# Attention statistics by aggregation on VectorE, with the power of -1/2 on GpSimd

**Profile.** One profiled execution on the slowest core, in us unless ns is written; L12 is line 12 of the kernel. 1 busy time (PEld: TensorE's weight loads), 2 busy tenths in 40 slices (PEclk: granted clock), 3 DMA queues, 4 the chain that ended last, 5 costly groups with the idle time before them and its releaser, 6 DMA issues. The chain is left out here.

```text
span 995.4 us, 19968 instructions
## 1 busy us (share of the span) xinstructions
PE 852.8 (86%) x5560; PEld 764.5 (77%) x5560; DVE 591.5 (59%) x1551; ACT 441.2 (44%) x881; POOL 517.5 (52%) x352
## 2 busy tenths in 40 slices
PE   4899997436999999999538998998379999999993
PEld 4798987425999999999427877997269999999992
DVE  7887664574555555555335564873945555555551
ACT  2435553233555555555213332344335555555551
POOL 2456655004777777877412330110057877777873
PEclk9999998558999999999859999998579999999997
DMA  9644456472444454444342004333824444444443
GB/s 306 225 170 148 170 167 219 152 302 62 71 72 76 79 83 68 76 78 79 45 143 84 1 1 162 114 127 106 301 62 71 82 76 78 80 72 73 80 66 37
DMA packets 80771, 111.12 MB, mean 112 GB/s; under 512 B 15200, under 2 KB 67040, under 8 KB 80160
## 3 DMA queue, kind: packets, MB, share of 16 engines
q0 software_dynamic: 27264, 37.82, 23.4%
q1 hardware_dynamic: 42528, 69.93, 20.2%
q10 hardware_dynamic: 10880, 2.11, 1.2%
HBM read 62.62 MB, written 47.22 MB: 110 GB/s over the span
## 5 line engine op out<-in xcount | busy, mean ns | idle before, releaser
L995 POOL DMA_INDIRECT m_xg<-row_table,m_idx x142 | 161.0, 1134 | 148.7 <-issue 75.5
L1103 DVE TENSOR_TENSOR m_ht_lo<-m_ht,m_ht_hi 128x512 fp32r<-128x512 f32 x142 | 98.4, 693 | 147.6 <-ACT m_ht L1053 147.6
L1052 ACT ACTIVATE m_ht_hi<-bank 128x512 fp32r<-128x512 f32 x142 | 85.1, 599 | 207.1 <-PE bank L1154 205.5
L1002 POOL DMA_INDIRECT out_x<-m_y_sc,m_idx x71 | 115.2, 1623 | 43.0 <-SPq L1025 22.8
L1002 POOL DMA_INDIRECT sum<-m_y_sc,m_idx x71 | 115.4, 1625 | 42.2 <-SPq L1025 19.7
L247 PE MATMUL bank<-w_hi,m_ht_hi 128*128 x568 | 101.9, 301 | 1.5 <-ACT m_ht_hi L1052 1.5
L247 PE MATMUL bank<-w_hi,m_xt_hi 128*128 x284 | 102.2, 441 | 1.1 <-ACT m_xt_hi L1039 1.1
L1087 DVE TENSOR_TENSOR m_h<-bank,m_b 128x512 f32<-128x512 f32 x142 | 97.1, 684 | 5.5 <-PE bank L252 5.5
L1097 DVE TENSOR_TENSOR m_y<-bank,m_b 128x256 f32<-128x256 f32 x142 | 60.3, 425 | 58.3 <-PE bank L252 57.8
L252 PE MATMUL bank<-w_hi,m_ht_lo 128*128 x568 | 90.5, 281 | 0.0
L252 PE MATMUL bank<-w_hi,m_xt_lo 128*128 x284 | 90.2, 399 | 0.0
(11 more groups left out here) (197 smaller groups left out, 1642.2 us busy)
## 6 DMA issues: line engine op xcount, KB each, us to landing
a_stage<-in_w SPq DMA_DIRECT2D x16, 512.0 KB, 4.1
w_low<-a_stage SPq DMA_DIRECT2D x16, 512.0 KB, 2.9
m_w_lo<-w_low SPq DMA_DIRECT2D x4, 2048.0 KB, 15.2
w_lo<-w_low SPq DMA_DIRECT2D x2, 2560.0 KB, 10.0
a_x_sb<-in_x SPq DMA_DIRECT2D x8, 512.0 KB, 9.5
sum<-a_x_sb SPq DMA_DIRECT2D x8, 512.0 KB, 2.9
row_table<-a_rows_sb SPq DMA_DIRECT2D x8, 512.0 KB, 3.7
m_b<-in_b SPq DMA_DIRECT2D x2, 2048.0 KB, 7.3
```

Source lines behind the costliest of these rows:

```text
L995: pool.indirect_dma_start(xg[s % RING][:, :], None, table, bass.IndirectOffsetOnAxis(idx[:, s:s + 1], 0)).then_inc(s_g[s % RING], 16)
L1002: pool.indirect_dma_start(total, bass.IndirectOffsetOnAxis(idx[:, s:s + 1], 0), y_sc[s % RING][:, :], None, compute_op=ALU.add).then_inc(s ...
L1052: act.activation(ht_hi[:, :, :], in_bank, ACT.Gelu).then_inc(f_ghi, 1)
L1103: dve.tensor_tensor(ht_lo[:, :, :], ht[:, :, :], ht_hi[:, :, :].bitcast(F32), ALU.subtract).then_inc(f_glo, 1)
```

**Old kernel.**

| what | value |
|---|---|
| median of 3 runs | 995.35 us (994.76 to 1000.57) |
| the profiled execution | 997.17 us, span 995.4 us |
| PE / DVE / ACT / POOL busy | 852.8 / 591.5 / 441.2 / 517.5 us |
| attention stage | about the first 205 us |
| PE busy, 85 to 160 us | 75.0 of 75.0 us, granted clock 1.00 |
| PE busy, 160 to 205 us | 24.2 of 45.0 us, granted clock 0.81 and 0.52 |

**Task.**

```python
def _layernorm(x, axis=-1, eps=1e-05):
    m = jnp.mean(x, axis=axis, keepdims=True)
    v = jnp.var(x, axis=axis, keepdims=True)
    return (x - m) / jnp.sqrt(v + eps)

# x: (2, 2048, 256) f32
def _L0_attn_a_ref(x, W_qkv, b_qkv, ln_w, ln_b):
    qkv = x @ W_qkv + b_qkv
    q, k, v = jnp.split(qkv, 3, axis=-1)
    scores = jnp.einsum('bid,bjd->bij', q, k) / scale
    scores = scores * _band_mask(T, ATTN_SPAN, x.dtype)[None, :, :]
    out = jnp.einsum('bij,bjd->bid', scores, v)
    return _layer_norm(out, ln_w, ln_b)

x = x + _L0_attn_a_ref(_layernorm(x, axis=-1), ...)
x = x + _L0_ffn_ref(_layernorm(x, axis=-1), ...)
x = x + _L0_attn_b_ref(_layernorm(x, axis=-1), ...)
x = x + _L0_ffn_ref(_layernorm(x, axis=-1), ...)
```

**Change tried.** The chain `moments` is no longer used in the attention stage. VectorE aggregates each tile's statistics with `bn_aggr` into mean and variance, adds the epsilon, and signals GpSimd, which raises to the power of -1/2 in one operation, put behind the two weight passes of its turn. The statistics of x have two places now, by the parity of the group. The front of a group (its normalised rows) moves from the start of the turn to behind the variances and uses the roots of the turn before. The shift of the residual moves behind the output's rows. GpSimd's first two roots stand ahead of its wait for the small weights.

```diff
@@ attention: VectorE
-                def moments_of(lo, hi):
+                def variances(lo, hi):
 
                     steps.wait()
-                    moments(dve, steps, hi - lo, of=st, at=lo)
+                    for i in range(lo, hi):
+                        steps.did(dve.bn_aggr(mean_var[:, i, :], st[:, i, :]))
+                    steps.wait()
+                    dve.tensor_scalar(var_eps[:, lo:hi], mean_var[:, lo:hi, 1], LN_EPS, None, ALU.add).then_inc(s_var, 1)
...
+            def of_x(g):
+                return 3 * GT * (g % 2)
+            def span(g):
+                return (0 if g + 2 < G and g % 2 == 0 else 2 * GT if g == G + 2 else 3 * GT if g == 1 else GT,
+                        GT if g == 0 else 2 * GT if g == 2 else 4 * GT if g + 2 < G and g % 2 else 3 * GT)
...
                 measure_x(0)
-                moments_of(0, GT)
+                variances(0, GT)
+                dve.wait_ge(s_rsq, 1)
                 front(0)
...
                 measure_x(1)
-                moments_of(0, GT)
+                variances(3 * GT, 4 * GT)
...
                 for g in range(G + 3):
-                    if g + 1 < G:
-                        front(g + 1)
                     if g + 2 < G:
                         measure_x(g + 2)
                     if g >= 4:
                         keep_logits(g - 4)
                     if 2 <= g < G + 2:
                         measure_out(g - 2)
...
-                    moments_of(lo, hi)
-                    if g >= 3:
-                        shift_of_residual()
+                    variances(*span(g))
+                    if g + 1 < G:
+                        dve.wait_ge(s_rsq, g + 2)
+                        front(g + 1)
+                    if g >= 2:
+                        dve.wait_ge(s_rsq, g + 3)
                     if 2 <= g < G + 1:
                         out_rows(g - 2)
                     elif g == G + 1:
                         last_rows(g - 2)
+                    if g >= 3:
+                        shift_of_residual()
@@ attention: GpSimd
-                pool.wait_ge(s_b, 16 * 6)
+                pool.memset(minus_half[:, :], -0.5).then_inc(s_power, 1)
+                pool.wait_ge(s_power, 1)
+
+                def roots(n, lo, hi):
+                    pool.wait_ge(s_var, n + 1)
+                    pool.tensor_tensor(rsq[:, lo:hi], var_eps[:, lo:hi], minus_half[:, lo:hi], ALU.pow).then_inc(s_rsq, 1)
...
-                for g in range(G + 1):
+                roots(0, 0, GT)
+                roots(1, 3 * GT, 4 * GT)
+                pool.wait_ge(s_b, 16 * 6)
+                for g in range(G + 3):
                     if g < G:
                         add_bias(g)
                     if 1 <= g <= EXPERTS:
                         left_of_weights(g - 1)
-                    if g >= 2:
+                    roots(g + 2, *span(g))
+                    if 2 <= g <= G:
                         residual(g - 2)
```

More of the change, by code:

```diff
@@ L279, in attention @@
             zeros = sb("zeros", [P, ROW], c=c)
-            st = sb("a_st", [P, 3 * GT, 6], c=c)
+            st = sb("a_st", [P, 4 * GT, 6], c=c)
             shift = sb("a_shift", [P, GT], c=c)
+            mean_var = sb("a_mean_var", [P, 4 * GT, 2], c=c)
+            var_eps = sb("a_var_eps", [P, 4 * GT], c=c)
+            rsq = sb("a_rsqrt", [P, 4 * GT], c=c)
+            minus_half = sb("a_minus_half", [P, 4 * GT], c=c)
+            def of_x(g):
[3 more added lines that the diff above has]
+                        GT if g == 0 else 2 * GT if g == 2 else 4 * GT if g + 2 < G and g % 2 else 3 * GT)
             s_x = [sem(f"a_x{g}") for g in range(G)]
@@ L291, in attention @@
             s_dve = sem("a_dve_steps")
+            s_power, s_var, s_rsq = sem("a_exponent"), sem("a_variances"), sem("a_rsqrts_ready")
             s_rows = sem("a_rows")
@@ L415, in normalise_1 @@
                         act.activation(rows1[:, g % 2, t, :], x_sb[:, g * GT + t, :], ACT.Identity,
-                                       scale=rs[:, 2 * GT + t:2 * GT + t + 1], bias=shift[:, t:t + 1]).then_inc(s_rows1, 1)
+                                       scale=rsq[:, 2 * GT + t:2 * GT + t + 1], bias=shift[:, t:t + 1]).then_inc(s_rows1, 1)
                 def take_turned(g):
@@ L464, in measure_x @@
                     for t in range(GT):
-                        steps.did(dve.bn_stats(st[:, t, :], x_sb[:, g * GT + t, :]))
+                        steps.did(dve.bn_stats(st[:, of_x(g) + t, :], x_sb[:, g * GT + t, :]))
                 def measure_out(g):
@@ L488, in front @@
                     for t in range(GT):
-                        dve.tensor_scalar(rows[:, g % 2, t, :], x_sb[:, g * GT + t, :], mean[:, t:t + 1], rs[:, t:t + 1],
+                        dve.tensor_scalar(rows[:, g % 2, t, :], x_sb[:, g * GT + t, :], mean_var[:, of_x(g) + t, 0:1], rsq[:, of_x(g) + t:of_x(g) + t + 1],
                                           ALU.subtract, ALU.mult).then_inc(s_rows, 1)
                 def shift_of_residual():
-                    dve.scalar_tensor_tensor(shift[:, :], mean[:, 2 * GT:3 * GT], -1.0, rs[:, 2 * GT:3 * GT],
+                    dve.scalar_tensor_tensor(shift[:, :], mean_var[:, 2 * GT:3 * GT, 0], -1.0, rsq[:, 2 * GT:3 * GT],
                                              ALU.mult, ALU.mult).then_inc(s_sh, 1)
@@ L501, in out_rows @@
                     for t in range(GT):
-                        dve.tensor_scalar(n_sb[:, t, :], o_sb[:, g % 2, t, :], mean[:, GT + t:GT + t + 1], rs[:, GT + t:GT + t + 1],
+                        dve.tensor_scalar(n_sb[:, t, :], o_sb[:, g % 2, t, :], mean_var[:, GT + t, 0:1], rsq[:, GT + t:GT + t + 1],
                                           ALU.subtract, ALU.mult).then_inc(s_n, 1)
@@ L509, in last_rows @@
                     for t in range(GT):
-                        dve.scalar_tensor_tensor(n_sb[:, t, :], o_sb[:, g % 2, t, :], mean[:, GT + t:GT + t + 1], lw[:, :],
+                        dve.scalar_tensor_tensor(n_sb[:, t, :], o_sb[:, g % 2, t, :], mean_var[:, GT + t, 0:1], lw[:, :],
                                                  ALU.subtract, ALU.mult).then_inc(s_n, 1)
@@ L513, in last_rows @@
                         dve.wait_ge(s_n, GT * g + t + 1)
-                        dve.scalar_tensor_tensor(x_sb[:, g * GT + t, :], n_sb[:, t, :], rs[:, GT + t:GT + t + 1], x_sb[:, g * GT + t, :],
+                        dve.scalar_tensor_tensor(x_sb[:, g * GT + t, :], n_sb[:, t, :], rsq[:, GT + t:GT + t + 1], x_sb[:, g * GT + t, :],
                                                  ALU.mult, ALU.add).then_inc(s_res, 1)
@@ L574, in _ @@
                         measure_out(g - 2)
-                    lo = 0 if g + 2 < G else GT if g < G + 2 else 2 * GT
-                    hi = 3 * GT if g >= 3 else 2 * GT if g >= 2 else GT
                     if g >= 4:
                         dve.wait_ge(s_rows1, GT * (g - 3))
-                    moments_of(lo, hi)
-                    if g >= 3:
-                        shift_of_residual()
+                    variances(*span(g))
[4 more added lines that the diff above has]
+                        dve.wait_ge(s_rsq, g + 3)
                     if 2 <= g < G + 1:
```

**Outcome.** Change in run time: -0.72%.

The changed kernel takes 989.03 us (median of 11 runs, 987.82 to 992.52) against 997.12 us of the kernel before beside it (median of 11, 990.95 to 1000.91): ratio 0.9928, 95% interval 0.9912 to 0.9944: by the ratio 7.2 us less, by the medians 8.1. The profiled execution took 988.46 us, its span is 986.7 us.

What follows compares the result with a forecast made beforehand. TensorE was taken to bound the attention stage's groups once they run, so only its waits for DVE count. Start 2.3, middle 4, steady groups nothing and end about zero were summed to -6 us: 989.5 us, range 984.5 to 995.0.

Steps and rivals of the forecast that it cites:

- The start: Start of the attention stage: group 0 begins earlier and most excess wait before group 1 goes, 2.3 us gained in all.
- group 0 begins 1.1 us earlier: Start of the attention stage: the front no longer waits for its own statistics, so group 0 begins 1.1 us earlier.
- most of the excess of the wait ahead of group 1 goes: Before 29.24 us: DVE reaches group 1's low part before its transposes are done, removing most excess of the 3.13 us wait.
- The middle: Wait of 2.79 us before 77.13 us goes almost wholly, with the half-speed stretch behind it (some 1.5 us): 4 us gained.
- statistics that are 1.2 us cheaper per set: Attention stage, one set of four: old arithmetic 3.1 us, new about 1.9 us with hand-offs, so about 1.2 us less.
- the power on GpSimd as 1.02 us: New arithmetic of the attention stage: one GpSimd power per set was priced at 1.02 us.
- The steady groups: Steady groups of the attention stage: no gain, since TensorE is full there.
- the strongest way to the other side: Roots behind two GpSimd weight passes: DVE and PE wait about 1 us in eight groups, giving 998 us; no separate chance.
- The end: End of the attention stage: earlier masks, the later shift and the last set come to about zero together.
- the masks: End of the attention stage: the masks after 168.37 us come 1.1 us earlier.
- the shift behind the last rows: End of the attention stage: group 6's shift behind two passes of 1.67 us costs 3.3 us less the 0.9 saved.
- the last set: End of the attention stage: the last set of statistics gives back 1.3 us.

**Why the prediction was right, and where its steps were off.**

The forecast was 989.5 us, 6 us less (its terms of 2.3 and 4 us add up to 6.3), by a gain at the start and one in the middle of the attention stage, nothing in the steady groups and nothing at the end. Measured were 989.03 us, ratio 0.9928 (0.9912 to 0.9944), 7.2 us less by the ratio. In two traces of each kernel the stage ends 5.75 us earlier on average (204.40 and 205.26 us against 199.44 and 198.71), the last matmul 6.7 us earlier.

**The main cause of the gain** is that TensorE no longer waits for VectorE in the fourth turn of the attention stage. Before, four normalising operations on VectorE met two weight passes of GpSimd back to back and took 4.91 us instead of 1.37; VectorE was late from there on, TensorE waited 2.79 us for masked scores at 77 us and ran at half speed for a while after (granted clock 0.50 from 77 to 79 us and 0.73 to 81), which cost another 1.6. With the change the transposes of the first residual come 6.5 us earlier, of which 4.4 us arise between 39 and 81 us. With the weight passes of the kernel before cut from 1024 to 8 columns and nothing else touched, those operations took 1.4 us in the first turns, the wait was gone, TensorE needed 37.8 us from the transposes of group 2 to those of the first residual, as with the change, instead of 42.2, and the stage ended 5.3 us earlier. VectorE itself waits for nothing from the start of that front to the masked scores (63.31 to 76.67 us), so the 3.5 us of the front come through to them. The length of the statistics' chain alone is not the cause. Nor is a slow front enough by itself: one of 4.79 us at 29 us in the kernel before made TensorE wait for nothing.

The Trainium skill, SBUF — State Buffer, section Who interferes with whom, says that VectorE in a 2-port mode, which `tensor_scalar` can enter, and GpSimd take one pair of ports for a whole instruction while the other one blocks fully. In the kernel before the trace agrees: a first operation of the front, begun at 63.31 us, took 1.85 us and ended as the first of the two passes did, the second one ended as the second pass did, and the whole front ended within a microsecond of that pass. In the changed kernel it does not: a power of 12 columns ran on GpSimd from 65.29 to 67.66 us, and the front beside it (65.12 to 66.49 us) kept its 1.37 us.

**The start: forecast 2.3 us, measured 2.1 and 2.7 us** at the transposes of group 2. Size and mechanism were right. The step "group 0 begins 1.1 us earlier" held for the transposes (10.91 to 9.81 us), but the matmuls behind them gained 0.8 us (14.95 to 14.19), as the low part of the weights was ready at 12.84 us, where it had been ready at 12.46. The step "most of the excess of the wait ahead of group 1 goes", worth 1.2 us in the forecast, gave 1.0: the wait of 3.13 us became 2.10. The rest is TensorE's speed, which was not in the sum. From its first matmuls to the next transposes group 0 took 11.30 us instead of 10.13, and group 1 took 8.40 us at full speed instead of 9.85, together 0.3 us less. A kernel that differs from the changed one only in a later place took 10.05 and 10.02 us for the two groups, as the kernel before did, and was still 2.0 us ahead of it at group 2. In the second traces the earlier matmuls gave 0.9 us, the wait 0.4 and the speed 1.5. So the change itself is worth 1.2 to 2.1 us here.

**The middle: forecast 4 us, measured 4.4.** Size and place were right, but the reason given lacked the main step: that the front leaves the weight passes of GpSimd stands nowhere in the forecast, so the size is in part luck. The forecast set out from statistics that are 1.2 us cheaper per set. It took the power on GpSimd as 1.02 us, its time for four columns; for 12 columns it is 2.38 us, so that a set of three costs VectorE 3.7 us until its roots (the powers of -1/2) are in use, against 3.2 us for the old chain. Two parts make it good: the front now fills 1.4 us of that time, and it no longer stands where the weight passes run. Each half was tried alone. With only the front moved, the old chain then stood ahead of it, TensorE got two new waits of 0.44 and 1.15 us, the stage ended 2.6 us earlier and the kernel's ratio was 0.9987 (0.9965 to 1.001). With only the new arithmetic, in the old order, the collision came a turn later, the front took 4.88 us and TensorE waited 1.43 us; the ratio was 0.9928 (0.9899 to 0.9957), because that kernel loses 3.3 us there and is 4.4 us shorter at the stage's end (45.4 against 49.8 us from the fifth residual's transposes to the last logits).

**The steady groups: forecast 0, measured 0.** From the first residual's transposes to the fifth's TensorE needed 74.76 us before and 74.80 us after, busy all the time, although VectorE waits up to 1.8 us for roots in these turns. That wait was the strongest way to the other side, at 998 us: it exists on VectorE, and TensorE never sees it.

**The end: forecast about zero, measured a loss of 1.5 us in the first pair of traces and 0.8 in the second.** The terms, from the first traces: the masks came 0.9 us earlier (forecast 1.1); TensorE then stayed at half speed longer and lost 1.1 us, which was not in the sum (and is spread: from the first pair of values to the next transposes it was 5.3 us in the changed kernel and 4.2 us in the kernel with the shift put ahead of the last rows, whose lists are the same up to there); the shift behind the last rows cost 2.7 us (forecast 2.4); the last set gave back 1.4 us (forecast 1.3). With the shift put ahead of the last rows the stage ended at 194.86 us instead of 199.44 and the kernel took 986.62 us, so the new place of the shift is the one part of the change that costs time in the stage. The whole time does not show it beyond its interval (ratio 0.9913, 0.9883 to 0.9943, against 0.9928).

**What is left open:** the rest of the first pair of traces, 3.3 us behind the last matmul, is no gain: in a second trace of each kernel the times from the last matmul to the end were exchanged (13.4 us before, 16.5 with the change). What decides between the two was not tried.

**What to carry to other kernels.**

Before pricing an operation on VectorE, look at what GpSimd runs beside it: four operations of `tensor_scalar`, one a tile, took 1.37 us or 4.9 us, and one of these dear sets was behind the only wait of the bottleneck engine between 30 and 165 us. Work that is moved to another engine should leave something to do while it is under way; here the front, with roots from the turn before, fills 1.4 of 2.4 us. In an in-order list put the small operation that others wait for (the shift of four columns) ahead of the long ones: two passes of 1.67 us ahead of it held it back by 3.2 us (176.31 to 179.48 us), and without them TensorE's next transposes came 3.6 us sooner.

**What the runs showed of the hardware that was not expected.**

- GpSimd's power grows with the columns: 1.10 us for 4, 1.69 us for 8, 2.38 us for 12 on 128 partitions, some 0.16 us a column. The old chain on VectorE took 3.1 us for 4 columns and 3.2 us for 12.
- Small operations of VectorE are held up too: with an addition of GpSimd on 128x1024 under way (17.64 to 20.00 us) the addition of epsilon on 128x4 took 1.66 us instead of 0.17, and ended as GpSimd's did. The statistics of a tile are not: four `bn_stats` took 1.39 us beside a weight pass (from 62.56 us, the pass from 62.78) as they did elsewhere.
- A front beside a power on GpSimd (65.12 and 65.29 us) keeps its 1.37 us, and the power hardly grows: 8 columns took 1.74 us beside a front and 1.65 us with none.
- Runs of the same instructions differ in the granted clock after the same wait: after 2.10 us of idleness at 27 to 28 us TensorE kept full speed in the two traces of the changed kernel, and fell to half for some 3 us in the kernel with the shift first. That is 1.5 us of spread from one place. Ahead of that wait TensorE had run slow for longer in the two traces with full speed behind it (group 0 took 11.30 and 10.91 us there, 10.05 in the other).
- In those slow stretches of group 0 the profile's granted clock reads 1.00 from 14 to 20 us, although a pair of matmuls of 512 columns takes 1.05 us at first and 0.62 later.
- The time from the end of the last matmul to the end of the span was 13.4 us in one trace and 16.5 or 16.7 in the other, for each kernel.
